# Attention keys projected once a head pair, and copied into the other partition half by VectorE

## The edit

The weights of a key fill now hold each head once, so that a pair of heads comes out of one matmul, head 0 in the lower partition half and head 1 in the upper. A bank takes two pairs; only the first two `KB` groups are single pairs. ScalarE makes the high part and VectorE the low part of each half in its own place, in two instructions each; VectorE then copies high and low parts of both heads into the other half, in four. The scores wait for a semaphore of these copies. The places of the key fills in the last ten steps change with `AHEAD` (step, slot, key groups, value products), and the `KB` groups of two pairs come in steps 0, 2 and 4. The load of the key weights reads one of the two copies in HBM.

```diff
-AHEAD = ((1, 2, 0, 2), (3, 2, 1, 0), (4, 2, 2, 0), (5, 1, 1, 0), (5, 2, 1, 2), (7, 1, 1, 0), (7, 2, 1, 2), (9, 0, 1, 0))
+AHEAD = ((1, 2, 0, 2), (3, 2, 1, 0), (4, 2, 1, 0), (5, 2, 1, 2), (7, 1, 1, 0), (7, 2, 0, 2))
+KEYS = {"KA": ((0, 1), (2, 3), (4, 5), (6, 7)), "KB": ((0,), (1,), (2, 3), (4, 5), (6, 7))}
...
-    for p in range(2, NP):
-        put(p - 2, 0, ("KB", g, p))
+    for i in range(2, len(KEYS["KB"])):
+        put(KEYS["KB"][i][0] - 2, 0, ("KB", g, i))
...
-        Kh = sb("Kh", [128, H, S], F32R)
-        Kl = sb("Kl", [128, H, S], F32R)
+        K = sb("K", [128, 2, H, S], F32R)
...
+        def half(r):
+            return slice(HD * r, HD * r + HD)
+
+        def key_view(name, r, part, lo):
 
             tokens = slice(0, READY) if name[0] == "KA" else slice(READY, S)
-            return keys[:, 2 * name[2]:2 * name[2] + 2, tokens]
+            pairs = KEYS[name[0]][name[2]]
+            return K[half(part), lo, 2 * pairs[0] + r:2 * pairs[-1] + r + 1:2, tokens]
...
-                sp.dma_start(wk_sb[:, :, :, :], wk[g]).then_inc(ld_wk, 16)
+                sp.dma_start(wk_sb[:, :, :].rearrange("p n (h d) -> p (n h) d", h=2), wk[g][:, :, 0, :]).then_inc(ld_wk, 16)
...
-                    kl, kh, x = key_views(Kl, name), key_views(Kh, name), product_view(name)
                     dve.wait_ge(split_hi, SPLIT[name] + 1)
-                    dve.tensor_tensor(kl, x, kh.bitcast(F32), ALU.subtract).then_inc(read_done(name), 1)
+                    dve.tensor_tensor(key_view(name, 0, 0, 1), product_view(name, 0),
+                                      key_view(name, 0, 0, 0).bitcast(F32), ALU.subtract)
+                    dve.wait_ge(split_hi, SPLIT[name] + 2)
+                    dve.tensor_tensor(key_view(name, 1, 1, 1), product_view(name, 1),
+                                      key_view(name, 1, 1, 0).bitcast(F32), ALU.subtract).then_inc(read_done(name), 1)
+                    wait_read(dve, name)
+                    for r in range(2):
+                        for lo in range(2):
+                            ins = dve.tensor_copy(key_view(name, r, 1 - r, lo), key_view(name, r, r, lo))
+                    ins.then_inc(k_doubled, 1)
...
-                    act.activation(key_views(Kh, name), product_view(name), ACT.Copy).then_inc(split_hi, 1)
+                    for r in range(2):
+                        act.activation(key_view(name, r, r, 0), product_view(name, r), ACT.Copy).then_inc(split_hi, 1)
...
-                    for h in range(2):
-                        mm = pe.matmul(Xf[:, READY * h:READY * h + READY],
-                                       wk_sb[:, 2 * name[2] + h, :, :].rearrange("p a d -> p (a d)"),
-                                       tnT[:, READY * half:READY * half + READY], start=True, stop=True)
+                    for j, p in enumerate(KEYS[kind][name[2]]):
+                        mm = pe.matmul(Xf[:, READY * j:READY * j + READY], wk_sb[:, p, :],
+                                       tnT[:, READY * late:READY * late + READY], start=True, stop=True)
...
-                        wait_read(pe, ("KA", g, p))
-                        wait_read(pe, ("KB", g, p))
+                        for kind in ("KA", "KB"):
+                            for i, pairs in enumerate(KEYS[kind]):
+                                if p == pairs[0]:
+                                    pe.wait_ge(k_doubled, DOUBLE[(kind, g, i)] + 1)
```

More of the change, by code:

```diff
@@ L165, in layer_fills @@
         put(every - 1, 0, ("KB", g + 1, 0), ("KB", g + 1, 1))
-        for s, slot, pairs, products in AHEAD:
-            names = keys[:pairs] + values[:products]
+        for s, slot, groups, products in AHEAD:
+            names = keys[:groups] + values[:products]
             place = at[own + s][slot]
             place[:] = names + place if slot else place + names
-            del keys[:pairs], values[:products]
+            del keys[:groups], values[:products]
         assert not keys and not values
@@ L179, in ahead_fills @@
 def ahead_fills(g):
-    return [("KA", g, p) for p in range(NP)], [("V", g, t, i) for t in range(QT - 1) for i in range(2)]
+    return [("KA", g, i) for i in range(len(KEYS["KA"]))], [("V", g, t, i) for t in range(QT - 1) for i in range(2)]
 def entry_fills(g):
@@ L186, in entry_fills @@
     return ([("T0", g, t) for t in range(QT)] + keys + values + [("Q", g, 0, i) for i in range(NQ)]
-            + [("KB", g, p) for p in range(2)])
+            + [("KB", g, i) for i in range(2)])
 def count_all():
-    bank, split, norm, bias, turns = {}, {}, {}, {}, {}
+    bank, split, double, norm, bias, turns = {}, {}, {}, {}, {}, {}
     used, added, rotation = [0] * BANKS, [0] * QT, [0, 0]
@@ L205, in fill @@
         if name[0] in ("KA", "KB", "Q"):
-            split[name] = len(split)
+            split[name] = 2 * len(split)
+        if name[0] in ("KA", "KB"):
+            double[name] = len(double)
     def normed(name):
@@ L233, in count_all @@
                     normed(name)
-    return bank, split, norm, bias, turns
-BANK, SPLIT, NORM, BIAS, TURNS = count_all()
+    return bank, split, double, norm, bias, turns
+BANK, SPLIT, DOUBLE, NORM, BIAS, TURNS = count_all()
 def build(nc, x, ctx, mask, cmask, w0, w0kv, w2, w2kv, rows0, rows2, cols0, cols2, wk, wq, wv, wo, ckv, cqo, ffw, cols,
@@ L263, in build @@
         first_sb = sb("first_sb", [128, 2, D])
-        wk_sb = sb("wk_sb", [128, H, 2, HD])
+        wk_sb = sb("wk_sb", [128, NP, 128])
         wq_sb = sb("wq_sb", [128, 2, NP, 128])
@@ L357, in build @@
         split_hi = sem("split_hi")
+        k_doubled = sem("k_doubled")
         scored = [sem(f"scored{h}") for h in range(2)]
@@ L389, in read_done, with product_view, query_view @@
             return fill_read[BANK[name][0]]
-        def key_views(keys, name):
+        def half(r):
+            return slice(HD * r, HD * r + HD)
+        def key_view(name, r, part, lo):
             tokens = slice(0, READY) if name[0] == "KA" else slice(READY, S)
-            return keys[:, 2 * name[2]:2 * name[2] + 2, tokens]
-        def product_view(name):
-            return spare(name)[:, :].rearrange("p (h k) -> p h k", h=2)
+            pairs = KEYS[name[0]][name[2]]
+            return K[half(part), lo, 2 * pairs[0] + r:2 * pairs[-1] + r + 1:2, tokens]
+        def product_view(name, r):
+            pairs = len(KEYS[name[0]][name[2]])
+            return spare(name)[half(r), 0:READY * pairs].rearrange("p (n k) -> p n k", n=pairs)
+        def query_view(name, r, part):
+            _, g, t, i = name
+            return Z[half(part), t % 2, r, 2 * i:2 * i + 2, :]
         def results(g, t):
@@ L436, in _ @@
                 if g:
-                    wait_read(sp, ("KB", g - 1, NP - 1), ("V", g - 1, QT - 1, 1))
-                sp.dma_start(wk_sb[:, :, :, :], wk[g]).then_inc(ld_wk, 16)
+                    wait_read(sp, ("KB", g - 1, len(KEYS["KB"]) - 1), ("V", g - 1, QT - 1, 1))
+                sp.dma_start(wk_sb[:, :, :].rearrange("p n (h d) -> p (n h) d", h=2), wk[g][:, :, 0, :]).then_inc(ld_wk, 16)
                 sp.dma_start(wv_sb[:, :], wv[g]).then_inc(ld_wv, 16)
@@ L450, in _ @@
                 if g > 1:
-                    sp.wait_ge(projected, 4 * NP * (g - 1))
+                    sp.wait_ge(projected, 4 * NP * (g - 1) + 1)
                 sp.dma_start(wo_sb[:, g % 2, :, :], wo[g]).then_inc(ld_wo, 16)
@@ L689, in take @@
                 if kind in ("KA", "KB"):
-                    kl, kh, x = key_views(Kl, name), key_views(Kh, name), product_view(name)
                     dve.wait_ge(split_hi, SPLIT[name] + 1)
-                    dve.tensor_tensor(kl, x, kh.bitcast(F32), ALU.subtract).then_inc(read_done(name), 1)
+                    dve.tensor_tensor(key_view(name, 0, 0, 1), product_view(name, 0),
[8 more added lines that the diff above has]
+                    ins.then_inc(k_doubled, 1)
                 if kind == "Q":
-                    _, g, t, i = name
-                    z = Z[:, t % 2, :, 2 * i:2 * i + 2, :]
                     xq = Xf[:, 0:256].rearrange("p (n q) -> p n q", n=2)
                     dve.wait_ge(split_hi, SPLIT[name] + 1)
-                    dve.tensor_tensor(z[HD:128, 0, :, :], xq[0:HD, :, :], z[0:HD, 0, :, :].bitcast(F32), ALU.subtract)
-                    dve.tensor_tensor(z[0:HD, 1, :, :], xq[HD:128, :, :], z[HD:128, 1, :, :].bitcast(F32),
+                    dve.tensor_tensor(query_view(name, 0, 1), xq[0:HD, :, :], query_view(name, 0, 0).bitcast(F32),
+                                      ALU.subtract)
+                    dve.wait_ge(split_hi, SPLIT[name] + 2)
+                    dve.tensor_tensor(query_view(name, 1, 0), xq[HD:128, :, :], query_view(name, 1, 1).bitcast(F32),
                                       ALU.subtract).then_inc(read_done(name), 1)
@@ L874, in take @@
                 if kind == "Q":
-                    _, g, t, i = name
-                    z = Z[:, t % 2, :, 2 * i:2 * i + 2, :]
```

(19 more changed lines are left out.)

## The computation

```python
def step(t, p):
    tn = _ln(t, norm_g, norm_b)
    t = _mha(tn, tn, skv, sq, sow, sob, tgt_mask) + t     # self-attention
    tn = _ln(t, norm_g, norm_b)
    t = _mha(src, tn, ckv, cq, cow, cob, src_mask) + t    # 32 context tokens
    tn = _ln(t, pg, pb)
    t = t + (jax.nn.relu(tn @ w1 + b1) @ w2 + b2)
    return (t, None)

def _mha(s, t, kv_w, q_w, o_w, o_b, mask):                # H = 16 heads of D = 64
    kv = s @ kv_w
    k, v = jnp.split(kv, 2, axis=-1)
    q = t @ q_w
    k, v, q = (_heads(k), _heads(v), _heads(q))
    scores = jnp.einsum('bhqd,bhkd->bhqk', q, k) * D ** (-0.5)
    scores = jnp.where(mask[:, None] == 0, jnp.float32(-1000000000.0), scores)
    attn = jax.nn.softmax(scores, axis=-1)
    o = jnp.einsum('bhqk,bhkd->bhqd', attn, v)
    o = o.transpose(0, 2, 1, 3).reshape(t.shape[0], t.shape[1], H * D)
    return o @ o_w + o_b
```

## Baseline

| | |
|---|---|
| time, median of 3 runs | 1966.04 us (1965.66 to 1967.08) |
| span of the profiled execution, slowest core | 1961.2 us |
| PE (TensorE matmul) busy | 1805.6 us, 92% |
| DVE (VectorE) busy | 1349.9 us, 69% |
| ACT (ScalarE) busy | 1280.9 us, 65% |
| POOL (GpSimd) busy | 303.5 us, 15% |
| mean granted TensorE clock | 0.980 of full speed |

### One profiled run, no edit

How to read it: one execution, slowest core, us unless ns; L and a number is a source line. 1 busy time by engine, 2 the same in 40 slices (tenths; PEclk the granted TensorE clock), 3 DMA queues, 4 the chain that set the end, 5 groups by cost and what they waited for, 6 DMA issues and landing times. The chain is left out here.

```text
span 1961.2 us, 43961 instructions; the slowest of 8 cores (1960.1 to 1961.2 us)
## 1 busy us (share of the span) xinstructions
PE 1805.6 (92%) x14957; PEld 1492.3 (76%) x14957; DVE 1349.9 (69%) x3548; ACT 1280.9 (65%) x3112; POOL 303.5 (15%) x666
## 2 busy tenths in 40 slices
PE   6999999999999999999976999999999999999996
PEld 4887788688778778868864887788688788778865
DVE  3687687577668768757744677587577677767754
ACT  3776676677667667667733766677577677667753
POOL 1012112101201201211111012112102201211210
PEclk9999999999999999999976999999999999999997
DMA  5200020020030002000030200110020020012000
GB/s 137 87 2 1 26 78 2 16 87 1 4 100 2 2 20 83 1 16 2 2 94 15 87 2 2 43 60 2 16 88 1 15 88 2 2 36 67 2 16 2
DMA packets 17704, 64.02 MB, mean 33 GB/s; under 512 B 4048, under 2 KB 6992, under 8 KB 13648
## 3 DMA queue, kind: packets, MB, share of 16 engines
q1 hardware_dynamic: 17488, 61.22, 10.6%
HBM read 61.15 MB, written 0.07 MB: 31 GB/s over the span
## 5 line engine op out<-in xcount | busy, mean ns | idle before, releaser
L916 ACT ACTIVATE Ms<-Ms,nmax 128x512 f32<-128x512 f32 x720 | 514.2, 715 | 284.0 <-DVE nmax L753 281.4
L753 DVE CUSTOM_DVE_ANT_0 Ms<-SC,cap 128x512 f32<-128x512 f32 x720 | 466.7, 685 | 95.9 <-PE SC L1119 93.6
L1132 PE MATMUL TR<-ident,Ms 128*128 128x128 f32 x2880 | 375.8, 273 | 2.9 <-ACT PT L929 1.1
L1132 PEld LDWEIGHTS TR<-ident,Ms 128*128 128x128 f32 x2880 | 329.5, 141 | 46.2 <-issue 30.7
L1155 PE MATMUL PV<-PT,V 128*64 128x128 f32 x5760 | 354.2, 276 | 0.0
L1118 PE MATMUL SC<-Kl,Z 128*128 128x512 f32 x720 | 323.2, 449 | 19.1 <-DVE Kl L693 19.1
L1155 PEld LDWEIGHTS PV<-PT,V 128*64 128x64 f32 x5760 | 310.7, 137 | 30.2 <-issue 30.2
L783 DVE COPY PT<-TR 128x512 f32<-128x512 f32 x360 | 247.5, 688 | 54.6 <-PE TR L1132 49.6
L1119 PE MATMUL SC<-Kh,Z 128*128 128x512 f32 x720 | 282.9, 393 | 0.0
L514 POOL COPY rx<-rinv 128x256 f32<-128x256 f32 x180 | 71.8, 399 | 990.6 <-DVE rinv L764 989.5
L929 ACT ACTIVATE PT<-TR 128x512 f32<-128x512 f32 x360 | 211.3, 587 | 11.0 <-PE TR L1132 7.1
(11 more groups left out here) (167 smaller groups left out, 2569.9 us busy)
## 6 DMA issues: line engine op xcount, KB each, us to landing
wk_sb<-wk SPq DMA_DIRECT2D x12, 1024.0 KB, 6.8
cqo_sb<-cqo SPq DMA_DIRECT2D x12, 1024.0 KB, 12.9
wv_sb<-wv SPq DMA_DIRECT2D x12, 512.0 KB, 8.5
ckv_sb<-ckv SPq DMA_DIRECT2D x12, 512.0 KB, 11.0
wq_sb<-wq SPq DMA_DIRECT2D x12, 512.0 KB, 13.3
wo_sb<-wo SPq DMA_DIRECT2D x12, 512.0 KB, 14.0
ffw_sb<-ffw SPq DMA_DIRECT2D x12, 512.0 KB, 3.6
rows_sb<-rows SPq DMA_DIRECT2D x12, 192.0 KB, 3.2
```

The source lines that it names most:

```text
L753: dve.tensor_tensor_reduce(Ms[:, n % 2, h, :], SC[h][:, :], cap[:, s // NP, :], -SCALE, 3.0e38, ALU.add, ALU.min, nmax[:, n % 2, h:h + 1]) ...
L916: act.activation(Ms[:, n % 2, h, :], Ms[:, n % 2, h, :], ACT.Exp, scale=-1.0, bias=nmax[:, n % 2, h:h + 1], accum_out=rsum[:, n // G % 2, ...
L1132: mm = pe.transpose(TR[h][:, c * 128:c * 128 + 128], Ms[:, m % 2, h, c * 128:c * 128 + 128], ident[:, :])
```

## Measured

New time over old: 1.074, so slower.

The changed kernel takes 2114.42 us (median; 2112.93 us at the lowest) against 1966.04 us, a ratio of 1.074 (95% interval 1.0685 to 1.0795): 148 us slower, far above the 2001 us that were forecast and outside the range.

A forecast was written before the change was run, and what follows sets the result against it. TensorE bounds a layer's steady part, a serial chain served by VectorE in program order bounds layer transitions. Ten transitions at 3.3 us plus 6 us for two entries, about 39 us, less some 4 us slack: 2001 us, 8 in 10 between 1958 and 2028.

The forecast's parts named there:

- A group of two pairs holds VectorE for 2.8 us: Per key group: two subtractions of 0.69 us and four copies of 0.35 us hold VectorE 2.8 us, where a pair held it 0.7.
- Two groups delay the chain: Layer's end, serial steps from mix to first scores: +1.9 us before the feed-forward's normalisation, +2.1 us before its residual add.
- The two earlier groups push the cross-attention by 0.8 us: Layer's end: the two earlier key groups push the cross-attention's passes, some of it in slack, +0.8 us.
- The start of the next layer gets 1.3 us earlier: First scores waited 1.46 us for the last key subtraction; that fill goes and two late single pairs are small: -1.3 us.
- TensorE's saving of some 3 us: First steps: a 2.8 us block ahead of the second mask pass costs about 2 us, TensorE's saving returns it: -0.2 us.
- Each of the two entries costs 3 us: The two stack entries: VectorE's added work costs +3 us in each, 6 us together.
- 3.3 us a passage: Sum of the terms for a layer's end and the next layer's first steps, +3.3 us in each of ten transitions.

## Looking back

### Why the prediction was right on the side and wrong on the size

The main cause is the 12.6 us of copies that VectorE makes in each layer. They stand in its fixed order ahead of passes that everything else waits for, at the one place of a layer where TensorE isn't the bound. With the copies left out in eleven of twelve layers the kernel took 1986.7 us, against 2114.4 with them and 1966.0 before. Left out were some 139 us of copies (eleven twelfths of 151.2), and 128 us came back: as much as nine tenths of the copy time, the clock that came back with it included.

- *A group of two pairs holds VectorE for 2.8 us.* Right: 0.68 + 0.69 + 1.53 = 2.9 us, as the four copies took 1.53 us together where 1.4 had been estimated from one wide pass.
- *Two groups delay the chain, the one ahead of the normalisation by 1.9 us and the one ahead of the feed-forward's residual add by 2.1.* Right, mechanism and size. The lag against the kernel before grew from 2.65 to 4.8 us at the first and to 7.0 us at the second. That it is order and not only amount was shown by moving the copies of a layer's last ten steps, unchanged, behind the chain: 2077.6 us, 37 us less, the add 5.4 us earlier.
- *The two earlier groups push the cross-attention by 0.8 us, with slack for the rest.* Right for the data and too small in all. The input of the cross-attention's last product was complete 0.8 us late, but the product itself started 2.65 us late. The second group held back an add that had to empty the product's PSUM bank. TensorE stood idle for 2.59 us, the last 1.96 of them for this bank alone. The forecast followed the chain's data and not the buffers.
- *The start of the next layer gets 1.3 us earlier, because the last fill is gone.* It was 0.5 us later (the lag went from 7.0 to 7.5 us). The two single pairs' copies come just ahead of the first scores, and the products there ran in part at the slow clock: sixteen small ones took 1.98 us where they had taken 1.09, and then four key matmuls 1.70 where four had taken 1.03. That is 1.6 us of the 1.8 between forecast and outcome.
- *In the first steps TensorE's saving of some 3 us pays for the block ahead of the second mask pass, -0.2 us in all.* A mask pass is VectorE's pass over the scores of a step, and a block is a group's subtractions and copies. This is the step that failed most: the lag went from 7.5 us at the first scores to 13.0 at the mask pass of step 6, +5.5. The forecast priced one block where a layer has three, behind the fills of steps 0, 2 and 4. For the first it was near: the lag of the mask passes rose by 2.5 us and fell back by 2.0. Behind the second it rose by 2.9 and fell back by 0.6, behind the third by 2.4 and 0.6. The mask pass waited behind the copies and the next step's scores behind the mask pass. When the copies were put behind the mask passes instead, the scores waited 1.97 and 1.92 us for the copies, and only 5 us of the whole time came back. So here another order helped little: whichever way the copies stood, something waited for them.
- *Each of the two entries costs 3 us.* Too small. In the first, from the first key matmul to the context's key matmuls, 30.5 us became 36.6, +6.1; the passage with the second grew by 18.7 us, some 5 more than the others. There too VectorE emptied banks late: TensorE waited twice for 1.86 us until a subtraction behind copies had read a bank.

The sum was thus 3.3 us a passage (from one layer's end to the next layer's end), and 13 to 15 were measured. Pricing a block at nearly its full duration was sound where it was done. In the first steps two of the three blocks were not priced at all, and a saving on TensorE was set against the wait for VectorE without a row to support it.

TensorE's saving is seen from the other side. With every key matmul issued twice, so that TensorE had as many as before, the lowest time was 2154.8 us, 42 us above the lowest of the changed kernel. So the halved matmuls do give back about 4 us a passage in this kernel. The trace shows a part of it in a layer's end, where the fill that VectorE waits for ahead of the residual add gets shorter (0.88 us of waiting instead of 1.74 and more). From step 31 of a layer to the first mask pass of the next it was 48.3 to 50.6 us in the changed kernel and 51.5 to 54.4 with the matmuls doubled (cores 2, 3, 6 and 7), while steps 6 to 31, where TensorE is busiest, took 100 us either way. With the copies left out no gain was left: 164.6 and 165.4 us a passage at full clock against 163.5 to 163.9 before.

The fallen clock is a result and the smaller part of the price. In the kernel before each of the eight passages from one layer's end to the next had a granted clock of 1.00. In the changed one TensorE waited 2.4 to 3.6 us at a time in a layer's end, and two stretches of 4 us around the next layer's first scores had a granted clock of 0.60 and 0.62, that is, mostly the 1.2 GHz level. The slowed products ahead of the first scores took 1.6 us more there. A passage with a mean clock of 0.98 took 177.0 us and one with 0.94 took 178.5. From these an estimate is 2 to 3 us a passage out of 13 to 15. The Trainium skill's page "TensorE: Matmul & The Clock Gate", section "HAM oscillation — how this bites in real kernels", tells the same course: a wait between groups of matmuls that is long enough puts the array back to its slow clock, and the next group starts slow. The trace agrees for the wait of 3.57 us, behind which this slow stretch began. Behind a wait of 2.59 us it went either way: four key matmuls took 1.03 us in this layer's end and 1.91 in the next one's. More matmul work did not help: with the matmuls doubled the clock was 0.96 and the time longer.

As the changed kernel is ordered, the scores' own wait for the copied halves is not the cause either: with the same copies written to a tensor that nobody reads, and the scores released without them, the kernel took 2125.5 us. It becomes one when the copies are moved. The Trainium skill's page "Perfetto Trace Analysis", section "Tensor Engine Instruction (MATMUL, LD_WEIGHTS)", says that VectorE and ScalarE take their instructions strictly first in, first out. This trace agrees: two residual adds in a layer's end each started within 0.05 us of the end of a block of copies.

What stays open: with the copies left out the kernel still took 20.6 us more than before (lowest against lowest). Some 6 us of that are the first entry, which kept its copies. How much of the rest is the splitting of a fill into two half-height passes, and how much the coarser groups of two pairs, no run shows.

### What to carry to other kernels

Where a serial chain crosses an in-order engine, price each instruction added ahead of it at its full duration until a row shows the slack, and follow the buffers (who must empty a bank) as well as the data. Count every block that a stretch takes, not the first alone. Work saved on the engine that is busiest overall doesn't pay for it, unless that engine is what the stretch waits for. Moving a block behind the chain helps only if its consumer is far enough away: here it regained 37 us in the layer's end and 5 us in the first steps.

### What the runs showed of the hardware

A float32 copy from SBUF to SBUF into the other partition half took 1.53 us for four of 64x512, 0.38 us each, where a subtraction of the same width that reads PSUM and SBUF took 0.68 us. The Trainium skill's page "VectorE: DVE Perf Modes", section "Mode 2×_2P — use both read ports for one tensor", says that a copy with source and destination in SBUF makes two results a cycle even in float32, and a two-source operation doesn't; the trace agrees. A subtraction with both sources in SBUF (the cross-attention's `XB<-XB,xmax`, 128x512) took 0.69 us as well, and so did a copy of 128x512 out of PSUM. No copy of this shape stays in its own partitions, so what crossing costs isn't shown; the pass over 2048 columns that does took 1.22 us, 0.30 for 512 columns, so by that estimate crossing costs at most 0.08 us. A half-height pass took as long as a full one (0.68 and 0.69 us for 64 and for 128 partitions): a pass that is split by partitions costs twice.

The granted clock, 1.00 in each of the eight passages before, fell for some us behind TensorE's longer waits, and by another amount from layer to layer of one run: 0.94 to 0.98 in passages with the same instructions. Sixteen matmuls of 64x128 took 1.98 us behind a wait of 3.57 us, and 1.09 us in the kernel with the copies of a layer's last ten steps moved later, behind one of 2.10 us.
